# Head pairs of the second attention: aggregates and gates with tokens on partitions, gated tiles transposed, one accumulated output projection for a pair

**Profiler page.** One profiled execution on the slowest core, in us unless ns is written; L12 is line 12 of the kernel. 1 busy time (PEld: TensorE's weight loads), 2 busy tenths in 40 slices (PEclk: granted clock), 3 DMA queues, 4 the chain that ended last, 5 costly groups with the idle time before them and its releaser, 6 DMA issues.

```text
span 300.1 us, 4770 instructions; the slowest of 8 cores (296.7 to 300.1 us)
## 1 busy us (share of the span) xinstructions
PE 256.0 (85%) x1623; PEld 214.4 (71%) x1623; DVE 214.3 (71%) x504; ACT 155.2 (52%) x315; POOL 139.8 (47%) x132
## 2 busy tenths in 40 slices
PE   7699653999987799689899797998969989898895
PEld 5468422766655588579799696798967989897784
DVE  7957890867835859865778958869787696857544
ACT  9643201555763144225776458267582676846242
POOL 9810296000000209772868479293892938361300
PEclk9979655799999999799999799799997999999998
DMA  6968994000004301420001303004030000000001
GB/s 165 237 219 120 122 129 55 2 4 3 3 1 148 133 0 24 151 109 0 1 2 22 137 0 122 3 0 159 0 123 2 0 3 0 0 2 0 0 3 35
DMA packets 7767, 16.83 MB, mean 56 GB/s; under 512 B 1280, under 2 KB 3840, under 8 KB 7744
## 3 DMA queue, kind: packets, MB, share of 16 engines
q1 hardware_dynamic: 6960, 15.42, 19.6%
q10 hardware_dynamic: 784, 1.11, 2.9%
HBM read 13.06 MB, written 0.26 MB: 44 GB/s over the span
## 4 chain that ended last, share of the span: by engine, by line
PE 37%; DVE 25%; issue 10%; DMA 9%; POOL 8%; ACT 8%; ACTq 0%; DVEq 0%; POOLq 0%; SPq 0%
PE psum L1453 8%; PE psum L1108 6%; DMA qs<-mT 5%; PE psum L1304 4%; DMA ffn_raw<-in_w 4%; PE psum L1479 3%; DVE attn L932 3%; DVE kst L939 3%; PE psum L1208 3%; PE psum L1225 2%; ACT qs L490 2%; PE psum L1188 2%; POOL ninv L447 2%; DVE big_lo L890 2%; POOL kvinv L443 2%
## 5 line engine op out<-in xcount | busy, mean ns | idle before, releaser
L803 DVE CUSTOM_DVE_ANT_0 xn<-psum,maskrow 128x512 f32<-128x512 f32 (+1 forms) x64 | 27.4, 487 | 12.8 <-PE psum L1188 12.3
L634 ACT ACTIVATE relu<-psum,bias,scale 128x256 f32<-128x256 f32 x64 | 31.9, 569 | 6.5 <-PE psum L1440 4.8
L404 POOL TENSOR_TENSOR w_lo<-w_raw,w_hi 128x512 fp32r<-128x512 f32 (+1 forms) x24 | 29.3, 1233 | 11.8 <-DVE w_hi L872 11.8
L567 ACT ACTIVATE U<-psum 128x512 f32<-128x512 f32 (+1 forms) x48 | 22.0, 530 | 23.3 <-PE psum L1213 23.3
L1453 PE MATMUL psum<-attn,vsb 128*128 128x256 f32 x128 | 33.6, 410 | 0.0
L932 DVE TENSOR_TENSOR attn<-relu 128x512 f32<-128x512 f32 x32 | 27.6, 868 | 4.1 <-ACT relu L634 4.1
L1453 PEld LDWEIGHTS psum<-attn,vsb 128*128 128x128 f32 x128 | 25.8, 212 | 3.4
L439 POOL TENSOR_TENSOR kvinv<-kvss,expo 128x8 f32<-128x8 f32 x8 | 13.1, 1636 | 29.4 <-DVE kvss L979 29.4
L353 POOL TENSOR_TENSOR varied<-mv,eps 128x2 f32<-128x2 f32 (+1 forms) x8 | 1.7, 212 | 53.6 <-DVE mv L736 53.5
L1208 PE MATMUL psum<-qs,ks 128*128 128x512 f32 (+1 forms) x64 | 18.3, 386 | 6.8 <-DMA qs<-mT 6.7
L1188 PE MATMUL psum<-ks,qs 128*128 128x512 f32 (+1 forms) x64 | 20.3, 445 | 2.7 <-DMA ks<-U 2.1
(11 more groups left out here) (207 smaller groups left out, 781.1 us busy)
## 6 DMA issues: line engine op xcount, KB each, us to landing
w_raw<-in_wb SPq DMA_DIRECT2D x8, 896.0 KB, 4.9
ffn_raw<-in_w SPq DMA_DIRECT2D x3, 768.0 KB, 10.8
qs<-U SPq DMA_DIRECT2D x12, 128.0 KB, 9.7
ks<-U ACTq DMA_DIRECT2D x8, 128.0 KB, 9.6
qw_raw<-in_wq SPq DMA_DIRECT2D x4, 256.0 KB, 5.3
U<-in_wqk SPq DMA_DIRECT2D x2, 384.0 KB, 6.3
xres<-in_x SPq DMA_DIRECT2D x2, 256.0 KB, 3.2
ks<-U SPq DMA_DIRECT2D x4, 128.0 KB, 12.5
```

The source lines that it names most:

```text
L404: pool.tensor_tensor(w_lo[p % 2][:, at], w_raw[p % 2][:, at], w_hi[p % 2][:, at].bitcast(F32), ALU.subtract).then_inc(w_lo_set, 1)
L567: act.activation(PT[:, k % 2, g, 512 * j:512 * j + n], bank[P2_BANKS[j][0]][:, 0:n], ACT.Exp, scale=float(DH) ** -0.5).then_inc(p2_exp, 1)
L634: act.activation(relu[hh][:, j, :], bank[SIM_BANKS[j // 2]][:, (j % 2) * OWN:(j % 2 + 1) * OWN], ACT.Relu, bias=bias[p % 2][:, j, hh:hh + ...
L803: last = dve.tensor_tensor_reduce(masked[:, (3 * n + j) % 2, c:c + w], bank[to][:, c:c + w], maskrow[:, S - w:S], 1.0, -3.0e38, ALU.add, A ...
```

**Old kernel.**

| what | value |
|---|---|
| median of 3 runs | 301.22 us (300.98 to 301.97) |
| span of the profiled execution, slowest core | 300.1 us (cores 296.7 to 300.1) |
| mean granted TensorE clock of that core | 0.929 |
| PE busy in 140 to 275 us, per 15 us | 11.94 to 15.00 us |
| DVE busy in the same stretches | 10.34 to 13.71 us |
| ACT busy | 6.96 to 10.87 us |
| POOL busy | 5.66 to 11.31 us |
| PE clock in the same stretches | 0.89 to 1.00 |
| whole span: PE, DVE, ACT, POOL busy | 256.0, 214.3, 155.2, 139.8 us |

**Task.**

```python
queries, keys, values = (l2norm(queries), l2norm(keys), l2norm(values))
sim = jnp.einsum('bhid,bhjd->bhij', queries, keys)
r = 1.0 / (jnp.exp(ls_iaw) + 1.0)[None, :, None, None]
attn = jnp.square(jax.nn.relu(1.0 - r * (1.0 - sim)))
aggr = jnp.einsum('bhij,bhjd->bhid', attn, values)
out = tanh_norm(aggr) * jnp.tanh(jax.nn.silu(gates))   # tanh(n) * (t / max(n, eps)), n = norm of a token's row
out = out * jnp.exp(ls_hws)[None, :, None, None]
out = out.transpose(0, 2, 1, 3).reshape(tokens.shape[0], tokens.shape[1], H * DV)
return out @ Wo
```

**Change tried.** The aggregate is made with tokens on partitions: 128 tokens of `attn` are the stationary operand and 128 columns of `vsb` move, for two token tiles and two heads into the four quarters of one PSUM bank (in the last pair the second head has a bank of its own). The gates are projected with tokens on partitions as well. ScalarE squares the aggregate in four pieces and sums each row as it does (`accum_out`), so TensorE's products with ones go. VectorE multiplies aggregate, factor and gate in one operation on each of four pieces, in the next iteration, behind the chain that makes the factor. The four gated tiles are transposed by TensorE; ScalarE copies the high part from PSUM, and VectorE (before: GpSimd) subtracts the low part. The output projection of a pair accumulates both heads in one bank, is issued an iteration later, and is added to `res` by one operation, another iteration later. The last pair still has the factor applied at the addition. `wo_hi` and `wo_lo` have four buffers, before three.

In the order of TensorE, iteration p ends with: aggregate of both heads, gates of p+1, transposes of the gated tiles of p-1, output projection of p-1. In that of ScalarE it ends with: squares of the aggregates, silu and tanh of the gates of p+1, high part of p-1.

```diff
@@ -44,6 +44,7 @@
 KC, VC, GC = 0, 2 * DK, 2 * DK + 2 * DV
 QW = 2 * 2 * DK
+NWO = 4
 FF = 704
...
@@ -131,8 +132,8 @@
         qw_hi = sb("qw_hi", [P, KD * QW], F32R)
         qw_lo = sb("qw_lo", [P, KD * QW], F32R)
-        wo_hi = sb("wo_hi", [P, 3, 2, DM], F32R)
-        wo_lo = sb("wo_lo", [P, 3, 2, DM], F32R)
+        wo_hi = sb("wo_hi", [P, NWO, 2, DM], F32R)
+        wo_lo = sb("wo_lo", [P, NWO, 2, DM], F32R)
         fsig = sb("fsig", [P, 2, S])
         hid = sb("hid", [P, 2, S])
...
@@ -156,12 +157,13 @@
         relu = [sb(f"relu{hh}", [P, TB, OWN]) for hh in range(2)]
         attn = [sb(f"attn{hh}", [P, TB, OWN]) for hh in range(2)]
-        silu = sb("silu", [P, 2, OWN])
-        gate = [sb(f"gate{i}", [P, 2, OWN]) for i in range(2)]
-        agg2 = [sb(f"agg2{hh}", [P, OWN]) for hh in range(2)]
-        gated = [sb(f"gated{hh}", [P, OWN]) for hh in range(2)]
-        g_hi = [sb(f"g_hi{hh}", [P, OWN], F32R) for hh in range(2)]
-        g_lo = [sb(f"g_lo{hh}", [P, OWN], F32R) for hh in range(2)]
+        silu = sb("silu", [P, TO, 2, DV])
+        gate = [sb(f"gate{i}", [P, TO, 2, DV]) for i in range(2)]
+        squared = sb("squared", [P, 2, TO, DV])
+        ssq = sb("ssq", [P, 2, TO])
+        gated = [sb(f"gated{i}", [P, TO, 2, DV]) for i in range(2)]
+        g_hi = [sb(f"g_hi{i}", [P, 2, OWN], F32R) for i in range(2)]
+        g_lo = [sb(f"g_lo{i}", [P, 2, OWN], F32R) for i in range(2)]
         nsq = sb("nsq", [P, 2, TO])
         ninv = sb("ninv", [P, 2, TO])
...
@@ -240,15 +242,18 @@
         SIM_BANKS = [5, 6]
-        def out_bank(n):
-            return ZB if n < H - 1 else XB
-        AGG_BANKS = [7, 5]
+        AGG_BANK, LAST_BANK = 7, 0
+        LAST_T = [XB, YB]
         KSS_BANK, KSS_AT = 5, OWN
-        NSS_BANK, NSS_AT = 7, OWN
+        LAST = NPAIR - 1
+        def agg_bank(p, hh):
+            return bank[LAST_BANK if p == LAST and hh else AGG_BANK]
+        def agg_of(p, t, hh):
+            c = (2 * t + hh) * DV
+            return agg_bank(p, hh)[:, c:c + DV]
         LN_TILES = (TB, TB, TB, TO)
...
@@ -404,8 +409,8 @@
                                            ALU.subtract).then_inc(w_lo_set, 1)
                     else:
-                        pool.tensor_tensor(wo_lo[:, p % 3].rearrange("p h c -> p (h c)"), w_raw[p % 2][:, KD * PW:],
-                                           wo_hi[:, p % 3].rearrange("p h c -> p (h c)").bitcast(F32), ALU.subtract).then_inc(w_lo_set, 1)
+                        pool.tensor_tensor(wo_lo[:, p % NWO].rearrange("p h c -> p (h c)"), w_raw[p % 2][:, KD * PW:],
+                                           wo_hi[:, p % NWO].rearrange("p h c -> p (h c)").bitcast(F32), ALU.subtract).then_inc(w_lo_set, 1)
             def low_queries(p):
@@ -446,12 +451,6 @@
                 pool.tensor_tensor(ninv[:, :, :].rearrange("p h t -> p (h t)"), nsq[:, :, :].rearrange("p h t -> p (h t)"),
                                    expo[:, 0:2 * TO], ALU.pow).then_inc(npow_set, 1)
-            def gated_low(p, hh):
-                pool.wait_ge(g_hi_set, 2 * p + hh + 1)
-                if p >= 1:
-                    pool.wait_ge(o_mm, 2 * (p - 1) + hh + 1)
-                pool.tensor_tensor(g_lo[hh][:, :], gated[hh][:, :], g_hi[hh][:, :].bitcast(F32), ALU.subtract).then_inc(g_lo_set, 1)
             for p in range(-1, NPAIR + 1):
...
@@ -469,14 +468,10 @@
                 if nxt:
                     key_norms(p + 1)
-                if cur:
-                    gated_low(p, 0)
                 if nxt:
                     value_norms(p + 1)
                 if ahead:
                     low_weights(p + 2, 2, 1)
-                if cur:
-                    gated_low(p, 1)
                 if p + 2 < NPAIR and p % 2:
                     query_norms(p + 2)
@@ -662,24 +657,31 @@
             def gates_out(p):
                 act.wait_ge(g_mm, p + 1)
-                act.activation(silu[:, :, :].rearrange("p h t -> p (h t)"), bank[ZB], ACT.Silu).then_inc(silu_set, 1)
+                act.activation(silu[:, :, :, :].rearrange("p t h d -> p (t h d)"), bank[ZB], ACT.Silu).then_inc(silu_set, 1)
                 act.wait_ge(silu_set, p + 1)
                 if p >= 2:
-                    act.wait_ge(gated_set, 2 * (p - 1))
-                act.activation(gate[p % 2][:, :, :].rearrange("p h t -> p (h t)"), silu[:, :, :].rearrange("p h t -> p (h t)"),
+                    act.wait_ge(gated_set, p - 1)
+                act.activation(gate[p % 2][:, :, :, :].rearrange("p t h d -> p (t h d)"), silu[:, :, :, :].rearrange("p t h d -> p (t h d)"),
                                ACT.Tanh).then_inc(gate_set, 1)
             def aggregate_squares(p, hh):
-                act.wait_ge(agg_mm, 2 * p + hh + 1)
+                act.wait_ge(agg_mm, 2 * p + (hh + 1 if p == LAST else 2))
                 if p >= 1:
-                    act.wait_ge(ss_mm, p)
-                act.activation(agg2[hh][:, :], bank[AGG_BANKS[hh]][:, 0:OWN], ACT.Square).then_inc(agg2_set, 1)
-            def gated_high(p, hh):
-                act.wait_ge(gated_set, 2 * p + hh + 1)
-                if p >= 1:
-                    act.wait_ge(o_mm, 2 * (p - 1) + hh + 1)
-                act.activation(g_hi[hh][:, :], gated[hh][:, :], ACT.Copy).then_inc(g_hi_set, 1)
+                    act.wait_ge(nsq_set, p)
+                    act.wait_ge(ssq_set, 2 * TO * (p - 1) + TO * (hh + 1))
+                for t in range(TO):
+                    act.activation(squared[:, hh, t, :], agg_of(p, t, hh), ACT.Square, accum_out=ssq[:, hh, t:t + 1]).then_inc(ssq_set, 1)
+            def gated_high(p):
+                act.wait_ge(gt_mm, p + 1)
+                if p >= 2:
+                    act.wait_ge(o_mm, p - 1)
+                act.activation(g_hi[p % 2][:, :, :].rearrange("p h t -> p (h t)"), bank[XB], ACT.Copy).then_inc(g_hi_set, 1)
+            def last_high(hh):
+                act.wait_ge(gt_mm, LAST + hh + 1)
+                act.wait_ge(o_mm, LAST - 1)
+                act.activation(g_hi[LAST % 2][:, hh, :], bank[LAST_T[hh]][:, 0:OWN], ACT.Copy).then_inc(g_hi_set, 1)
             def norm_tanh(p):
...
@@ -713,12 +715,17 @@
                 if cur:
                     aggregate_squares(p, 0)
-                    gated_high(p, 0)
+                if cur and nxt:
+                    aggregate_squares(p, 1)
                 if nxt:
                     gates_out(p + 1)
-                if cur:
+                if cur and prv:
+                    gated_high(p - 1)
+                if p == LAST:
                     aggregate_squares(p, 1)
-                    gated_high(p, 1)
+                if p == LAST:
+                    last_high(0)
+                    last_high(1)
                 if p + 2 < NPAIR and p % 2:
...
@@ -877,9 +884,9 @@
             def high_out(p):
-                if p >= 3:
-                    dve.wait_ge(o_mm, 2 * (p - 2))
-                dve.tensor_copy(wo_hi[:, p % 3].rearrange("p h c -> p (h c)"), w_raw[p % 2][:, KD * PW:]).then_inc(w_hi_set, 1)
+                if p >= NWO:
+                    dve.wait_ge(o_mm, p - NWO + 1)
+                dve.tensor_copy(wo_hi[:, p % NWO].rearrange("p h c -> p (h c)"), w_raw[p % 2][:, KD * PW:]).then_inc(w_hi_set, 1)
             def ffn_dve(v):
...
@@ -989,18 +996,41 @@
                 dve.tensor_tensor(scale[p % 2][:, :, :], inv[:, 0], inv[:, 1], ALU.mult).then_inc(scale_set, 1)
-            def gate_aggregate(p, hh):
-                dve.wait_ge(agg2_set, 2 * p + hh + 1)
+            def gate_aggregate(p):
+                dve.wait_ge(factor_set, p + 1)
                 dve.wait_ge(gate_set, p + 1)
-                if p >= 1:
-                    dve.wait_ge(g_lo_set, 2 * (p - 1) + hh + 1)
-                dve.tensor_tensor(gated[hh][:, :], bank[AGG_BANKS[hh]][:, 0:OWN], gate[p % 2][:, hh, :], ALU.mult).then_inc(gated_set, 1)
+                if p >= 2:
+                    dve.wait_ge(gt_mm, p - 1)
+                for t in range(TO):
+                    for hh in range(2):
+                        last = dve.scalar_tensor_tensor(gated[p % 2][:, t, hh, :], agg_of(p, t, hh), norm[:, 3, hh, t:t + 1], gate[p % 2][:, t, hh, :],
+                                                        ALU.mult, ALU.mult)
+                last.then_inc(gated_set, 1)
+            def gate_last(hh):
+                dve.wait_ge(ssq_set, 2 * TO * LAST + TO * (hh + 1))
+                dve.wait_ge(gate_set, LAST + 1)
+                dve.wait_ge(gt_mm, LAST - 1)
+                dve.tensor_tensor(gated[LAST % 2][:, :, hh, :], agg_bank(LAST, hh).rearrange("p (t h d) -> p t h d", t=TO, h=2)[:, :, hh, :],
+                                  gate[LAST % 2][:, :, hh, :], ALU.mult).then_inc(gated_set, 1)
+            def gated_low(p):
+                dve.wait_ge(g_hi_set, p + 1)
+                if p >= 2:
+                    dve.wait_ge(o_mm, p - 1)
+                dve.tensor_tensor(g_lo[p % 2][:, :, :].rearrange("p h t -> p (h t)"), bank[XB],
```

(163 more changed lines are left out.)

**Estimate beforehand.** The prediction took TensorE's fixed order to set the pace. It summed 11 us of new wait and 3 us of gate operations, less 2 us at the end and 3 us of relief, to +9 us: 310 us, range 300 to 319.

**Outcome.** Change in run time: +4.4%.

The kernel after takes 314.52 us (median of 4 runs, 314.15 to 317.82), beside 301.6 us for the kernel before in the same session. The ratio is 1.0443, with a 95% interval of 1.0389 to 1.0497: 12.9 us slower. Some executions of every kernel are slowed by a lower clock on the cores of one die; medians in microseconds count them, ratios leave them out.

The account below looks back on a forecast made before the run.

Parts of the forecast that it names:

- The new wait: TensorE before the output projection: a 2.49 us chain against 0.65 us of transposes, about 1.9 us a pair, 11 us in six.
- the 8.9 us that TensorE waited for the normalised queries: TensorE's one repeated wait where the change acts, 8.9 us in all, taken as staying in the sum.
- the way to a faster kernel: VectorE delivers queries earlier, 8.9 us vanish, clock nearer 1.0, ScalarE hides the round trip: 296 us; chance of faster 0.19.
- The gate operations ahead of the squares: Gate operations and addition ahead of the second head's squares, aggregates back to back: about 0.5 us a pair, 3 us added.
- The end of the stage: At the end, products with ones leave the path and the norm chain runs beside the projection: about 2 us back.
- The relief elsewhere: GpSimd's low parts no longer delay scales, VectorE no longer waits for squares of the aggregates: 3 us back.
- The half for the scales: The part of the 3 us back that came from GpSimd's low parts no longer delaying the scales.
- TensorE's own work: Hardly moves: products with ones go, 2.0 us, transposes come, 1.3 us, per two pairs; aggregates cost about the difference.

Follow-up runs that it names:

- the swap of order: Kernel after with transposes of the gated tiles ahead of the gates' projection on TensorE, high part ahead of silu and tanh on ScalarE: 305.44 us, ratio 1.0094.

**Why the forecast of slower held, and which of its steps failed.**

**The main cause.** The changed kernel took 314.5 us in place of 301.6 because the output projection was put directly behind the transposes of the gated tiles, while the high part that it needs stands behind silu and tanh of other gates in ScalarE's queue, and the low part behind that. TensorE waited 13.0 us for the low part, 2.2 us in each of six pairs, and half clock followed five of these waits. With nothing changed but the transposes put ahead of the gates' projection and the high part ahead of silu and tanh, the kernel took 1.0094 times the time of before, where the change had taken 1.0443. With the projection moved behind the next similarities as well, it was 1.0043 (1.0005 to 1.0082). So about four fifths of the loss, (4.43 - 0.94) / 4.43 = 79%, go by the first of these kernels to the order of the queues and not to the layout, and 90% by the second. These shares hold the half clock that came with the wait. Which of the two moves in the first kernel did how much wasn't timed.

**The new wait was found, and sized nearly right.** The forecast set silu, tanh, a high and a low part against the transposes, and made it 1.9 us a pair and 11 us in six pairs. The trace has 2.17 us a pair and 13.0 us in six.

**What it costs was not the whole of it.** The sum took the 8.9 us that TensorE waited for the normalised queries as staying, and named their end only as the way to a faster kernel. They fell to 2.8 us. From one first relu of a pair to the next, two iterations that had waited 2.6 us for the queries grew by only 0.7 and 0.4 us; in three others, where that wait had been 1.7 and twice 0.7 us, the time grew by about 2.5. When the new wait was taken away by the swap of order, the one for the queries came back to 6.1 us. The two waits partly stand for each other, so neither can be subtracted in full. The likely reason, argued and not tested by itself, is that the other engines catch up while TensorE stands still at the end of a pair.

**The gate operations ahead of the squares cost less than was put down.** The forecast added 3 us, 0.5 us a pair, because the gate operations and the addition now stand ahead of the second head's squares and the two aggregates follow each other. In the changed kernel TensorE waited 1.6 us for these squares, in five waits of 0.3 us, and 1.3 us more in front of the aggregates in three waits for which the profile names no releaser; before there was none of either.

**The end of the stage was read wrongly.** The forecast had the chain of the norms run beside the last projection and give 2 us back. From the last similarity to the first statistics behind the pairs it takes 13.0 us after and 11.0 before: 2.0 us more. Three reasons are in the timeline of the kernel after:

```profile
283.98 2.02 PE L1491 MATMUL psum<-vsb,attn 128*128 128x128 f32 x16 [1.26 <-DVE gated L1007]
...
288.69 0.20 ACT L673 ACTIVATION_READ_ACCUMULATOR squared<-psum 128x1 f32 x1
...
290.55 0.42 DVE L1028 TENSOR_TENSOR g_lo<-psum,g_hi 128x256 fp32r<-128x256 f32 x1 [0.88 <-ACT g_hi L684]
290.89 0.16 DVE L1033 TENSOR_SCALAR nsq<-ssq 128x4 f32<-128x4 f32 x1
...
292.69 0.69 DVE L1054 TENSOR_TENSOR res<-psum,res 128x512 f32<-128x512 f32 x1
293.51 1.88 DVE L1061 SCALAR_TENSOR_TENSOR res<-psum,norm,res 128x256 f32<-128x256 f32 x4
```

The last pair's first aggregate waits 1.26 us until the pair before it has been gated out of the shared bank. And the sums of squares are there at 288.9, but VectorE has the operation that uses them (L1033) behind the last low part in its queue, and takes it up at 290.89. So the chain does not run beside the projection's operands but behind them. Then the addition of the pair before (L1054, 0.69 us) stands ahead of the last additions (L1061). In the kernel before, the same two operations are

```profile
279.35 0.16 DVE L1002 TENSOR_SCALAR nsq<-psum 128x4 f32<-128x4 f32 x1 [1.83 <-PE psum L1464]
...
281.27 1.89 DVE L1026 SCALAR_TENSOR_TENSOR res<-psum,norm,res 128x256 f32<-128x256 f32 x4
```

From the last similarity to the use of the sums it takes 8.5 us after (282.4 to 290.9) and 7.1 before (272.2 to 279.35), 1.3 us more although the products with ones are gone; from there to the last additions 2.6 and 1.9 us, 0.7 more. The Trainium skill, "PSUM — Partial Sum Buffer", section "Engine vs sequencer instructions", says that the queues of ScalarE, VectorE and GpSimd are strict FIFO. The trace agrees: the sums lay ready for 2.0 us behind the low part. That the order of the code puts them there could be read from the diff.

**The relief elsewhere gave nothing that can be seen.** The forecast gave 3 us back for GpSimd's low parts, which delayed the scales, and for VectorE's waits on the squares. GpSimd is 12 us less busy and VectorE 11, and no iteration but the first came out shorter. The half for the scales was not there to be won: in the kernel before, relu waited for the scales at the first pair alone, and else for the similarities (us in total, times, longest, 140 to 285 us):

```profile
ACT relu L634 <- PE psum L1440: 4.8, 7, 0.8
...
ACT relu L634 <- DVE scale L990: 1.4, 1, 1.4
```

VectorE's waits for the squares of the aggregates, 17.7 us, went, and it waits elsewhere: 24.5 us for the high part and 18.4 us for relu.

**TensorE's own work was even, as forecast.** A head's aggregate is 16 matmul records that start 0.112 us apart, where it was 8 of twice the columns 0.216 us apart: 1.79 against 1.73 us a head, 1 us in all 16 heads. The transposes cost about 0.4 us a pair less than the products with ones had.

**The clock was left out of the sum.** The profiled core's mean fell from 0.929 to 0.916. Counted as each stretch of 3 us times one minus its granted clock, from 140 to 299 us, the cores lost 5.3 to 9.2 us before and 11.6 to 12.0 after. With eight matmuls put into the wait the ratio moved from 1.0443 (1.0389 to 1.0497) to 1.0352 (1.0305 to 1.0399). On the four cores of that kernel that lost only 5.1 us to the clock, the spans were 307.0 to 308.6 us, where the same cores had 310.9 to 312.3. So the half clock behind the wait is worth about 3 of the 12.9 us. That is an estimate from one profiled execution each.

The forecast of 310 us was 4.5 us short. The end of the stage (2.0 us more, in place of 2 less) is 4 of that. That the stretch of the pairs came out near the forecast (10.2 us up to the last similarity, where the terms for it add up to 11) is in part luck: 2 us too few for the wait, 3 us of relief that did not come and a clock that was not counted stand against 6.1 us less of waiting for the queries.

**What to carry to other kernels.**

When an operand of the next step is made by a chain over other engines, count what stands ahead of each link in its engine's queue, and what is left on the waiting engine to cover it: here 2.5 us against 0.65, and the wait behind it brought half clock as well. An operation that waits holds all behind it, so look on every engine of the chain for what the next iteration needs there. Here the change took 1.0443 times the time of before. Moving the projection later mended TensorE's queue in part and left relu behind the scales (1.0256, and 1.0219 with bias and scale put ahead of the low part); starting the chain earlier mended both at once (1.0094).

**What the runs showed of the hardware.**

- A square with a row sum on ScalarE is two records: 0.28 us for 128x128 and 0.206 us more to read the accumulator. The four accumulated squares of a pair sum up to 4 x 0.48 us, 1.9 us, and take 1.15 us in the timeline, as successive records overlap; before, the squares alone were 2 x 0.384 us.
- Plain fp32 matmul records of 128 moving columns started 0.112 us apart at full clock, and such of 256 columns 0.216 us apart. So twice the stationary tiles for half the columns cost next to nothing. The Trainium skill, "TensorE: Matmul & The Clock Gate", section "Step-by-step: what each phase is for", says that the next weights are loaded while a matmul runs; the trace agrees, with 16 loads in 1.86 us beside 16 matmuls in 1.96 us.
- Behind five of the six waits of 2.17 us in the kernel after, TensorE was granted 1.2 in place of 2.4 GHz for about 3 us; behind the sixth it stayed at 2.4. In the kernel before, the three longest waits in the pairs (1.7, 2.6 and 2.6 us) were followed by half clock, and the three of 0.7 us were not. The granted clock behind one wait of 2.17 us was 0.67 (218 to 221 us) and 0.76 (221 to 224), and 1.00 on either side. Within the projection that followed this wait (weight product, start us, us), the record grows from 0.29 to 0.41 us, and the starts move from 0.12 to 0.21 us apart:

```profile
218.66 0.29 PE L1516 MATMUL psum<-wo_lo,g_hi 128*128 128x256 f32 x1
...
219.02 0.41 PE L1516 MATMUL psum<-wo_lo,g_hi 128*128 128x256 f32 x1
```
